# Projecting keys and values once per token and mixing the projections, with values brought into group order through memory

## The diff under test

Keys and values are projected once, for own tokens (`own_keys`, `own_values`), and the projections themselves are mixed by R. For values that is `sorted_values`, with 64x64 weights and 128 columns in each matmul. For keys it needs them with tokens on the partitions, so `keys_turn` transposes K2's own half, and `sorted_keys` mixes with 64x64 weights and 64 columns. Hidden rows are no longer mixed or turned. Tokens stay in natural order (u t) in turn-major form instead of group order, and values reach the group layout of V2 through a DRAM buffer `v_d`: nine stores and eight loads a slot on SyncE's queue, which also holds the w1 load and the row stores.

```diff
...
 def a_uses(prep, sort):
     order = ["xT"] * sort
-    order += [f"mix{k}" for k in range(6)] * prep
-    order += ([f"K2{k}" for k in range(6)] + ["KL"] + [f"V2{k}" for k in range(6)] + ["VL0", "VL1"]) * prep
+    order += ([f"Vo{k}" for k in range(4)] + [f"Ko{k}" for k in range(3)] + [f"Vs{k}" for k in range(4)] +
+              [f"Kt{k}" for k in range(3)] + ["KL"] + [f"Ks{k}" for k in range(4)] + ["VL0", "VL1"]) * prep
     order += ["RT0", "RT1"] * sort
     return {name: k for k, name in enumerate(order)}
...
+K_PARTS = ((0, 4), (4, 6))
+V_PARTS = ((0, 512), (512, 256))
 X_PARTS = (0, 2, 8, 20, 32)
+V_LOADS = 2 * W
...
-        sorts, hb = turned_R[:, 0:SH * NU], turned_R[:, SH * NU:SH * NU + TPB * D]
+        sorts = turned_R[:, 0:SH * NU]
+        V_srt = [turned_R[:, SH * NU:2 * SH * NU], feats[:, :]]
         mixed_kv = sb("mixed_kv", [P, 3, SH * NT])
-        hm = mixed_kv[:, 0, :].rearrange("p (h n) -> p h n", h=SH)
+        V_tok = mixed_kv[:, 0, 0:2 * SH * DH].rearrange("p (a n) -> p a n", a=2)
+        K_tok = mixed_kv[:, 0, 2 * SH * DH:4 * SH * DH]
         w_turned = mixed_kv[:, 0, 0:SH * P]
         q_area = sb("q_area", [P, E * FC * D])
         Q2 = q_area[:, 0:HP * NT].rearrange("p (h n) -> p h n", h=HP)
-        hTg = q_area[:, HP * NT + 2 * NG * P:(HP + 1) * NT + 2 * NG * P]
+        hTn = q_area[:, HP * NT + 2 * NG * P:(HP + 1) * NT + 2 * NG * P]
         K2 = mixed_kv[:, 1, :].rearrange("p (h n) -> p h n", h=SP_)
         KL = sb("KL", [P, LP, NT + 2 * W])
         V2 = mixed_kv[:, 2, :].rearrange("p (g n) -> p g n", g=NG)
...
+        v_d = nc.dram_tensor("values", (2, W, NU, SH * DH), F32, kind="Internal").ap()
...
+            def turn_values(b):
+                au = a_uses(*slot_kinds(b)[1:3])
+                if not (isinstance(b, int) and b < 0):
+                    sp.wait_ge(v2_ld, 16 * V_LOADS * (b + 1))
+                    sp.sem_inc(values_turn, 1)
+                sp.wait_ge(act_evac, a_base(b) + au["Vo3"] + 1)
+                sp.dma_start(v_d[0].rearrange("(a s) u c -> (s u) a c", s=2), V_tok).then_inc(own_st, 16)
+                sp.wait_ge(act_evac, a_base(b) + au["Vs3"] + 1)
+                for s2 in range(2):
+                    for a in range(2):
+                        for s in range(2):
+                            sp.dma_start(v_d[1, 2 * a + s2].rearrange("u (j s d) -> s u j d", s=2, d=DH)[s],
+                                         V_srt[s2][s * NU:(s + 1) * NU, :].rearrange("p (j a d) -> p a j d", a=2, d=DH)[:, a]
+                                         ).then_inc(srt_st, 16)
+                sp.wait_ge(own_st, 16 * (b + 2))
+                sp.sem_inc(values_turn, 1)
+                sp.wait_ge(srt_st, 16 * V_LOADS * (b + 2))
+                sp.sem_inc(values_turn, 1)
+            def load_values(b):
+                if not (isinstance(b, int) and b < 0):
+                    sp.wait_ge(pv_full, PAIRS * (b + 1))
+                for k in range(2):
+                    for t in range(W):
+                        at = k * GQ + t * GU
+                        sp.dma_start(V2[at:at + GU, :, :], v_d[k, t].rearrange("(g u) c -> u g c", g=NG)).then_inc(v2_ld, 16)
...
-            with sp.Fori(0, NB - 3) as m:
-                store_rows(m)
-            last_slot = NB - 2
-            sp.wait_ge(vec_full, v_base(last_slot) + v_uses(*slot_kinds(last_slot)[0:3])[f"Q{HP // 2 - 1}"] + 1)
-            sp.dma_start(w1[:, 0:E, :], w1_d.rearrange("e d f -> d e f")).then_inc(ffn_ld, 16)
-            sp.dma_start(w1[:, E, :], ws1_d).then_inc(ffn_ld, 16)
-            store_rows(NB - 3)
+            for b in range(-1, FIRST_LOOP):
+                turn_values(b)
+                load_values(b)
+            with sp.Fori(FIRST_LOOP, AFTER_LOOP) as b:
+                turn_values(b)
+                load_values(b)
+                store_rows(b - 1)
+            for b in range(AFTER_LOOP, NB - 1):
+                turn_values(b)
+                if b == NB - 2:
+                    sp.wait_ge(vec_full, v_base(b) + v_uses(*slot_kinds(b)[0:3])[f"Q{HP // 2 - 1}"] + 1)
+                    sp.dma_start(w1[:, 0:E, :], w1_d.rearrange("e d f -> d e f")).then_inc(ffn_ld, 16)
+                    sp.dma_start(w1[:, E, :], ws1_d).then_inc(ffn_ld, 16)
+                load_values(b)
+                store_rows(b - 1)
...
-                v.tensor_copy(Q2[:, 2 * k:2 * k + 2, :].rearrange("p h (g u t) -> p (h g) t u", g=NG, t=W),
-                              bk[:, :].rearrange("p (x t u) -> p x t u", t=W, u=GU)).then_inc(vec_evac, 1)
+                v.tensor_copy(Q2[:, 2 * k:2 * k + 2, :].rearrange("p h (u t) -> p h t u", t=W),
+                              bk[:, :].rearrange("p (h t u) -> p h t u", h=2, t=W)).then_inc(vec_evac, 1)
...
-                a.copy(by_turn(hTg[:, :]), hTt[:].rearrange("p t (g u) -> p t g u", g=NG))
-                a.copy(by_turn(hT_hi), hTt[:].rearrange("p t (g u) -> p t g u", g=NG)).then_inc(hT_ready, 1)
+                a.copy(hTn, hTt[:].rearrange("p t u -> p (t u)"))
+                a.copy(hT_hi, hTt[:].rearrange("p t u -> p (t u)")).then_inc(hT_ready, 1)
...
+            def own_values(use):
+                for k in range(4):
+                    u, bk = use(f"Vo{k}")
+                    at, width = V_PARTS[k % 2]
+                    evac(u, bk, V_tok[:, k // 2, at:at + width], bk[:, 0:width])
+            def sorted_values(use, half):
+                at, width = V_PARTS[half]
+                for s2 in range(2):
+                    u, bk = use(f"Vs{2 * half + s2}")
+                    evac(u, bk, V_srt[s2][:, at:at + width], bk[:, 0:width])
...
+            def own_keys(use):
+                for i in range(3):
+                    u, bk = use(f"Ko{i}")
+                    evac(u, bk, K2[:, 2 * i:2 * i + 2, 0:NT], bk[:, :].rearrange("p (j n) -> p j n", j=2))
+            def turned_keys(use):
+                for i in range(3):
+                    u, bk = use(f"Kt{i}")
+                    evac(u, bk, K_tok[:, i * 512:(i + 1) * 512], bk[:, :])
+            def sorted_keys(use, half):
+                j0, j1 = K_PARTS[half]
+                out = K2[:, j0:j1, NT:2 * NT].rearrange("p j (a s u) -> p s j a u", a=2, s=2)
+                for s2 in range(2):
+                    u, bk = use(f"Ks{2 * half + s2}")
+                    evac(u, bk, out[:, s2], bk[:, 0:(j1 - j0) * 2 * NU].rearrange("p (j a u) -> p j a u", a=2, u=NU))
...
                     turn(m, *use("xT"))
                 if prep:
-                    mixed(use)
-                if prep:
-                    keys(use, range(3))
+                    if not (isinstance(b, int) and b < 0):
+                        act.wait_ge(own_st, 16 * (b + 1))
+                        act.wait_ge(srt_st, 16 * V_LOADS * (b + 1))
+                    own_values(use)
+                    own_keys(use)
+                    for half in range(2):
...
+                    turned_keys(use)
                     local_keys(use)
+                    sorted_keys(use, 0)
                 if att:
                     pv = (pvbank, vbank[(v_parity(b) + v_uses(att, prep, sort)["out"]) % 2])
-                    for u in range(2):
-                        prob_turned(b, u)
+                    prob_turned(b, 0)
+                if prep:
+                    sorted_keys(use, 1)
+                if att:
+                    prob_turned(b, 1)
                 if sort:
...
-            def mix(i, use):
-                o = [open_a(*use(f"mix{2 * i + s}")) for s in range(2)]
-                for T in ((i,) if i < 2 else (0, 1)):
-                    for s in range(2):
-                        rows = slice(s * NU, (s + 1) * NU)
-                        at, cols = (slice(0, 8 * NU), slice(0, 8 * NU)) if i < 2 else \
-                            (slice(T * 4 * NU, (T + 1) * 4 * NU), slice(8 * NU, 12 * NU))
-                        last = t_.matmul(o[s][:, at], lhsT=hb[rows, T * P:(T + 1) * P], rhs=sorts[rows, cols],
-                                         start=True, stop=True)
-                        if i < 2 or T == 1:
-                            last.then_inc(act_full, 1)
+            def own_values(k, use):
+                o = open_a(*use(f"Vo{k}"))
+                at, width = V_PARTS[k % 2]
+                col = 2 * HD + LH * DH + at
+                t_.matmul(o[:, 0:width], lhsT=hTn[:, (k // 2) * P:(k // 2 + 1) * P], rhs=w_all[:, col:col + width],
+                          start=True, stop=True).then_inc(act_full, 1)
+            def sorted_values(half, use):
+                o = [open_a(*use(f"Vs{2 * half + s2}")) for s2 in range(2)]
+                pe.sem_inc(mixing_turn, 1)
+                j0, j1 = K_PARTS[half]
+                last = [None, None]
+                for j in range(j0, j1):
+                    for s2, s in ((0, 0), (1, 1), (0, 1), (1, 0)):
+                        rows, h = slice(s2 * NU, (s2 + 1) * NU), 2 * j + s
```

(162 more changed lines are left out.)

## The computation

```python
x = L0_attn_x                                   # (16, 256, 128)
h = _layernorm(x) * (1 + ca) + sa
# attention on h, t = 256, 64 buckets of w = 4 tokens
q = _merge_heads(x @ w_q, h)
k, v = jnp.split(x @ w_kv, 2, axis=-1)
...
feats = jnp.concatenate([bq.sum(2), bk.sum(2)], axis=-1)
R = jax.nn.softmax(jax.nn.relu(jnp.einsum('bud,bdv->buv', feats, W)), axis=-1)
bk_r = jnp.einsum('buv,bvtd->butd', R, bk)      # the sorted keys
bv_r = jnp.einsum('buv,bvtd->butd', R, bv)      # the sorted values
bk2 = jnp.concatenate([bk_r, bk], axis=2)
bv2 = jnp.concatenate([bv_r, bv], axis=2)
attn2 = jax.nn.softmax(jnp.einsum('buie,buje->buij', bq, bk2) * dh ** (-0.5), axis=-1)
sink_out = jnp.einsum('buij,buje->buie', attn2, bv2)
out = jnp.concatenate([local_out, sink_out], axis=1)   # ... @ w_out + b_out
x = x + ga * out
x = x + gb * experts(_layernorm(x) * (1 + cb) + sb)
```

## Where the time went without the edit

| What | Value |
|---|---|
| time, median of 3 | 1034.06 us (1033.71 to 1036.1) |
| profiled execution, own time | 1041.06 us |
| its span | 1039.1 us |
| PE busy | 889.5 us (86%) |
| DVE busy | 653.6 us (63%) |
| ACT busy | 531.5 us (51%) |
| POOL busy | 323.7 us (31%) |
| granted TensorE clock, slices 2 to 26 of 40 | 9 tenths or more |
| DMA traffic in the first two slices of 26 us | 280 and 168 GB/s |
| DMA traffic in slices 3 to 20 | 0 to 6 GB/s |
| stretch 300 to 360 us | PE 57.31, DVE 45.29, ACT 35.24, POOL 13.97 us busy; clock 1.00 |

### Its profile

The page is one execution under the profiler, slowest core; times in us unless marked ns, Lnnn a source line. Parts: engine busy times, 40 slices in busy tenths (PEclk is TensorE's granted clock), DMA queues, the critical chain, the costliest instruction groups (busy, mean ns, idle before and its releaser), DMA issues.

```text
span 1039.1 us, 30820 instructions
## 1 busy us (share of the span) xinstructions
PE 889.5 (86%) x10799; PEld 762.5 (73%) x10800; DVE 653.6 (63%) x2000; ACT 531.5 (51%) x1307; POOL 323.7 (31%) x282
## 2 busy tenths in 40 slices
PE   5889999999999999999999999579968778886850
PEld 4668778778778788788788788469867677776850
DVE  5763955955955956846747746647656566655626
ACT  3456556556556556566566566135534434443430
POOL 1311202202202202202202202100048877776771
PEclk9999999999999999999999999778989979988995
DMA  9500000000000000000000002040013322232238
GB/s 280 168 1 2 2 6 1 4 5 0 5 5 0 5 5 0 5 5 0 5 5 0 7 7 93 7 126 5 2 25 41 42 35 39 39 42 36 39 41 242
DMA packets 53040, 35.81 MB, mean 34 GB/s; under 512 B 8884, under 2 KB 48880, under 8 KB 52864
## 3 DMA queue, kind: packets, MB, share of 16 engines
q1 hardware_dynamic: 38304, 23.89, 7.7%
q0 software_dynamic: 12800, 9.83, 7.1%
q10 hardware_dynamic: 1888, 1.44, 0.5%
HBM read 21.69 MB, written 13.46 MB: 34 GB/s over the span
## 4 chain that ended last, share of the span: by engine, by line
PE 50%; DVE 23%; issue 12%; DMA 7%; DVEq 4%; ACT 2%; POOL 1%; ACTq 0%; POOLq 0%; SPq 0%
PE bank L1525 7%; PE bank L1596 6%; PE bank L1605 6%; PE bank L1557 6%; DMA ffn_sum<-Pe,scatter_at 5%; PE bank L1580 4%; DVE Mt L658 4%; DVE q_area L703 3%; PE bank L1501 3%; DVEq L992 2%; PE bank L1491 2%; PE bank L1453 2%; PE bank L1889 2%; PE bank L1522 1%; PE bank L1900 1%
## 5 line engine op out<-in xcount | busy, mean ns | idle before, releaser
L482 POOL TENSOR_TENSOR Pe<-smask,Sc 128x512 f32<-128x512 f32 x92 | 107.1, 1196 | 345.1 <-DVE Sc L689 345.1
L1139 ACT COPY mixed_kv<-bank 128x512 f32<-128x512 f32 (+1 forms) x288 | 151.8, 569 | 98.1 <-PE bank L1516 47.3
L528 POOL DMA_INDIRECT ffn_sum<-Pe,scatter_at x72 | 119.1, 1655 | 38.9 <-DVE gather_at L1001 18.9
L717 DVE TENSOR_TENSOR x<-bank,gates 128x256 f32<-128x256 f32 x16 | 6.8, 425 | 180.1 <-PE bank L1605 180.1
L1453 PEld LDWEIGHTS bank<-split 128*128 128x128 f32 x768 | 96.2, 191 | 27.4 <-ACT mixed_kv L1139 11.4
L1453 PE MATMUL bank<-split 128*128 128x256 f32 x768 | 109.2, 292 | 4.6 <-DVE q_area L703 4.6
L1356 ACT ACTIVATE mixed_kv<-bank,biasT 128x128 f32<-128x128 f32 x288 | 82.1, 368 | 54.2 <-PE bank L1889 53.7
L518 POOL DMA_INDIRECT Pe<-ffn_rows,gather_at x72 | 71.5, 993 | 86.3 <-DVE gather_at L1001 64.9
L1525 PE MATMUL bank<-w_all,mixed_kv 128*64 128x64 f32 x1536 | 94.7, 222 | 0.0
L1525 PEld LDWEIGHTS bank<-w_all,mixed_kv 128*64 128x64 f32 x1536 | 92.1, 138 | 0.0
L1522 PE MATMUL bank<-w_all,q_area 128*64 128x512 f32 (+1 forms) x256 | 91.5, 499 | 0.0
(11 more groups left out here) (259 smaller groups left out, 1859.7 us busy)
## 6 DMA issues: line engine op xcount, KB each, us to landing
ffn_sum<-Pe SPq DMA_DIRECT2D x2, 2112.0 KB, 18.1
gates<-gate_rows SPq DMA_DIRECT2D x1, 2048.0 KB, 10.1
ffn_rows<-h_row SPq DMA_DIRECT2D x16, 128.0 KB, 1.9
w<-in_L_ffn_W_dram SPq DMA_DIRECT2D x1, 2048.0 KB, 8.0
h2T<-ffn_sum SPq DMA_DIRECT2D x4, 512.0 KB, 5.9
w<-ffn_sum SPq DMA_DIRECT2D x4, 512.0 KB, 6.0
out_dram<-x SPq DMA_DIRECT2D x4, 512.0 KB, 3.2
x<-in_L_attn_x_dram SPq DMA_DIRECT2D x2, 768.0 KB, 9.4
```

What stands on the lines that cost most here:

```text
L482: nc.gpsimd.tensor_tensor(*spread_of(j), ALU.mult).then_inc(p_ready, 1)
L528: nc.gpsimd.indirect_dma_start(sums_d[k % 2], bass.IndirectOffsetOnAxis(ap=scatter_at[:, k:k + 1], axis=0), y[k], None, compute_op=ALU.add ...
L1139: a.copy(out, in_).then_inc(act_evac, 1)
```

## Forecast, written ahead of the run

TensorE was taken to bound the loop: 11.7 us removed and 7.7 added leave 4.0 us less a slot, of which 3.1 us returns in 15 slots, 46 us, giving 988 us, range 971 to 1010.

## Timing with the edit

Faster: a run takes 5.6% less time than it did.

The changed kernel takes 976.52 us (median, 973.44 to 979.03) against 1033.88 us before in the same runs: ratio 0.9442, 95% interval 0.9412 to 0.9472, 57 us faster. The profiled span fell from 1039.1 to 977.3 us.

What follows compares the result with a forecast made beforehand.

Steps and rivals of the forecast that it cites:

- the 39.3 us of the forecast: Length of one loop slot before the change, which TensorE's work was said to fill almost without a gap.
- TensorE sets the pace, in full clock: In the loop's slots TensorE works almost without a gap at the full granted clock; VectorE holds it only briefly between scores.
- The removed work: TensorE, each slot: mixing 3.2 us, projection of sorted keys 2.7, values 5.6, two transposes 0.2; together 11.7 us.
- The added work: TensorE, each slot: own values 2.6 us, sorted keys 2.0, sorted values 1.8, twelve transposes 1.3; together 7.7 us.
- The bank wait: Pairs of sorted tiles need banks that ScalarE must first empty, guessed at 0.6 us.
- VectorE's second norm: In a slot, the norm ends about 1 us later while TensorE asks for it some 4 us earlier.
- What a slot gives back: Of 4.0 us less TensorE work, 3.1 us comes back in each of 15 slots, 46 us.
- Nothing from the first preparation: Ahead of the loop: the forecast summed only 15 slots at 3.1 us, 46 us, with no gain counted here.
- The trip of the values beside everything else: Through DRAM on idle queues: stores at most 20 us, then loads 6 to 9 us; it should not show.
- The forecast's 44 us of room: Some 44 us lie between the last evacuation of values and their use, time for the trip through memory.
- The way to slower that the forecast named: Stores and loads taking 44 us a slot instead of 30 become the loop's period: 1105 us; chance of slower 0.08.

## Afterwards

### Why the prediction was right, and which terms were off

The forecast was 988 us, between 971 and 1010, from a TensorE-bound loop that loses 4.0 us of work a slot; 976.5 us were measured.

**What the change did, the main cause.** Before, the sorted keys and values needed the hidden rows mixed by each head's weights, 3.2 us of TensorE in each slot, and then a projection of every mixed row. Now keys and values are projected once and their projections mixed. A slot of the loop went from 39.75 to 35.89 us (the 39.3 us of the forecast was a misreading, which left the sum of work untouched). Neither half does that: with keys alone changed the kernel took 1038.8 us (ratio 1.0062, 1.003 to 1.0093), with values alone 1052.0 us (1.0176, 1.0133 to 1.0219), against 0.9442 for both, since the mixing can go only when both stop using it. By slots, the halves cost 0.3 and 1.1 us and the whole brings 3.7 us; of the 5.1 us between them the mixing is 3.2, TensorE's waits between the scores, which both halves keep, are 0.8, and a second wait for a bank, which values alone have, is 0.8. It also takes the new order: own values and own keys stand between the groups of scores, where the mixing stood. With the same matmuls but own values and keys behind the last scores, the kernel took 1051.2 us (ratio 1.0148 to the kernel before, 1.0087 to 1.0209).

**TensorE sets the pace, in full clock: right for both kernels, but conditional.** The traces show it granted 2.4 GHz through the loop before and after, but for 3.4 us in the first slot before. That it is so is due to the work between the scores. With the mixing simply left out of the kernel before, TensorE idled 1.0 to 1.5 us ahead of each group of scores, its clock fell to 1.2 GHz for 3 to 10 us of a slot, and the kernel became 27 us slower, with less work (1063.4 us). This case's traces thus agree with what the Trainium skill, "TensorE: Matmul & The Clock Gate", section "What's actually happening", states, that the lower clock is the default and "activity releases the throttle".

**The removed work, 11.7 us a slot: not contradicted.** Mixing 3.2, projections of sorted keys 2.7, values 5.6, two transposes 0.2 us were read from the trace before, and all those groups are gone.

**The added work, 7.7 us: 8.0 us measured.** Own values took 2 x 1.49 = 3.0 us instead of 2.6; sorted keys 1.8 instead of 2.0; sorted values 1.8 as said; the transposes 1.5 instead of 1.3. Pricing 64x64 matmuls by the local scores of the same form held well: 48 matmuls of 64 columns, spread over the four quarters of the array, took 1.78 us, 37 ns each. The Trainium skill, "TensorEngine Tiling (Array Packing)", section "Key Properties", says that tiles operate independently; the trace agrees: before the change, sorted values of 64 columns, one behind the other in the same half of the array, stepped at 2 x 59 = 117 ns a matmul.

**The bank wait, 0.6 us guessed: 0.71 us measured**, between the halves of the sorted values. A second wait of 0.2 us, for ScalarE's copy ahead of the last product of probabilities and values, was not foreseen.

**VectorE's second norm: right.** The forecast had it end about 1 us later than before and TensorE ask some 4 us earlier, so that it is just ready. It ends 28.1 us after the slot's start instead of 27.3, and TensorE asks for it after 28.7 us instead of 32.4. Only 0.6 us are left there: work taken from TensorE ahead of this point would soon meet VectorE.

**What a slot gives back, 3.1 us: the step that failed; it was 3.9 us.** The forecast took 0.9 us off the 4.0, although it had the norm just ready and so only 0.6 us of bank waits to subtract. And it left out that TensorE's waits for VectorE before, 0.41 us twice between the scores and 0.28 us at the queries, would be filled by the longer work placed there. With measured numbers: 11.7 - 8.0 - 0.7 - 0.2 + 1.1 = 3.9 us.

**Nothing from the first preparation: wrong.** The forecast counted the 15 slots alone. The first scores start at 53.7 instead of 59.5 us. The first preparation has no scores beside it, so the work saved shows in full. The mixing there lasted from 30.50 to 38.19 us, in passes of 2.1 us instead of 1.06 with ScalarE's copies of 0.57 us exposed between them; own values now take 5.06 us. Both are about the lengths of the lower clock. The granted clock shows it only in the run with the trip made once, whose first preparation is the same as the changed kernel's: 0.50 from 14 to 34 us. In the runs before and after, the profile shows no change of the clock ahead of about 40 and 35 us. On the profiled executions, 5.8 us here and 54.7 us in the fifteen slots (39.79 to 36.14 us on average), with 1.3 us behind them, make up the 61.8 us between the spans; the medians lie 57 us apart.

**The trip of the values beside everything else: right, with both terms off.** Eight scattered stores were issued from 464.98 us and landed about 7 us later, where 20 us had been allowed; the loads, 6 to 9 us by the forecast, took about 13 us. They still landed some 18 us before the first matmul that reads them (issued at 481.24 us in a slot that starts at 452.46 us; read 24 us into the next). The forecast's 44 us of room left out that the loads must wait for the last outputs of the batch before, which read the same tile: SyncE waited 9.1 us for them, and 31 us lie between the first issue and the first use. With the trip made only for the first batch the kernel took 977.4 us (ratio 0.9472, 0.9427 to 0.9516), the same within half a per cent. The way to slower that the forecast named, a trip of 44 us a slot, was far from happening, with about 7 us of stores and 13 us of loads.

### What to carry to other kernels

When two products read a costly intermediate, price the change for both at once: each half alone can lose and the whole still win. And before work is taken off the bounding engine, look at what it stands between: matmuls that fill waits for another engine are cheaper than they look, and here their removal cost more than they did, by the waits and by the clock together. Put what remains into those gaps.

### What the runs showed of the hardware

With idle gaps of 1.0, 1.5 and 1.5 us around score bursts of 1.1 us, in a slot of 41 to 44 us that was otherwise nearly full, the granted clock stood at 1.2 GHz for 3.4 us in the slot read with own values and keys behind the scores, and for 10.2 us in that with the mixing left out, where it fell during the second gap. It returned to 2.4 GHz while TensorE worked without a gap. In the kernel before, with gaps of 0.41 us between the scores, the clock fell only once in the loop, for 3.4 us in the first slot behind a gap of 1.84 us. The kernel with values alone changed, with gaps of 0.8 us at most, kept it at 2.4 GHz through the loop.

Float32 matmuls of 64x64 weights and 64 columns, spread over the four quarters of the array, issue fast: the chain has 64 records in 1.16 us, 18 ns each, two records to a matmul. Those of 64 columns on one half of the array, in the kernel before, stepped at 59 ns a record.
